# A two-layer pairwise-product kernel: layer 1 with another tile shape, chunk 1 rotated on TensorE, and loads laid out in packed form

### Which function is being tuned?

```python
# x: (512, 40, 32)   W0: (40, 40, 128)   W1: (40, 64, 128)
h0 = relu(einsum('bid,bjd,ijs->bsd', x, x, W0) + b0[None, :, None])
next_hidden, direct0 = h0[:, :64, :], h0[:, 64:, :]
direct1 = relu(einsum('bid,bjd,ijs->bsd', x, next_hidden, W1) + b1[None, :, None])
y = concatenate([direct0, direct1], axis=1).sum(axis=-1)
```

### Which lines change?

- Layer 1's tiles hold 16 rows of h by 8 rows of x. So chunk by chunk `x_copies` has 5 row blocks in place of 10, in two buffers by turns, and `h_copies` has 4 blocks in place of 2. PSUM holds two of the four at a time: ScalarE puts the second two in place once the products with the first two are made. There are still 20 tiles.
- TensorE rotates the rows of chunk 1 too (8 pairs read from `banks`, in place of 4); `x_rot` is loaded for chunks 2 and 3 alone, in two pieces each from an array that the host has laid out by partition. `x_thrice`, the first rows, and both halves of layer 0's weights come from such arrays too, and the weights of the rotated order are masked there and not by ScalarE.
- Every chunk's h spreads by a DMA and ScalarE, but for the first two blocks of chunk 0, which TensorE spreads by one float32 product each in place of two fast ones on a high and a low part.
- Up to four tiles (two pairs) are formed by one VectorE instruction where the new rule of `groups()` allows it. The order of the pairs, their modes (19 native, 29 pool, 8 dve, against 19, 27, 10), the lags and the number of warm-up products (12 against 9) differ.

```diff
...
 K1 = 128
-H_ROWS, X_ROWS = 32, 4
+H_ROWS, X_ROWS = 16, 8
 H_COPIES, X_COPIES = HALF // H_ROWS, F // X_ROWS
+H_BANKS = 2
 T1 = H_COPIES * X_COPIES
 T = T0 + T1
-PAIRS0 = (T0 + 1) // 2
-X_PAIRS = X_COPIES // 2
-PAIRS_OF = ((0, 0), (1, 0), (0, 1), (1, 1), (2, 0), (2, 1), (3, 0), (4, 0), (3, 1), (4, 1))
+PAIRS0, PAIRS1 = (T0 + 1) // 2, T1 // 2
+HALVES = H_COPIES // H_BANKS
+def tiles_of_layer1():
+    made = []
+    for half in range(HALVES):
+        a, b = H_BANKS * half, H_BANKS * half + 1
+        made += [(x, a) for x in range(X_COPIES)] + [(X_COPIES - 1, b)] + [(x, b) for x in range(X_COPIES - 1)]
+    return made
+TILES1 = tiles_of_layer1()
...
-STEADY = "11111111011000"
+ROT_PAIRS = START * PAIRS0
+ROT_BANK = (0, 1, 2, 0, 1, 2, 1, 2)
+STEADY = "11111001111100"
 LAST = "1111111111"
-START_MODES = "NNNN" "DNND"
-CHUNK_MODES = "NPNNNPPNPDPNPP", "NPPDPPPNNPNPNP", "PDPNPPDPPD", "PPNDPPDPPD"
+START_MODES = "NNNN" "NPNP"
+CHUNK_MODES = "NNDNPPPNPDPPPN", "PNDPPPPPNDPPPN", "PNDPPPNDPP", "PNDPPPNDPN"
...
 ACT_LAG, DVE_LAG = 7, 10
-START_ACT_LAG = (1, 2)
+START_ACT_LAG = (4, 6)
+THRICE_AT = {2: 9, 3: 20}
...
-H_LOW_AT, H_COPY_AT = 7, 6
-W0_HI_AT, THRICE_AT = 4, 2
-THRICE_LAG = 5
+ROTATE_AT = {0: (0, 1, 2, 3), 2: (4, 5), 4: (6, 7)}
+H_COPY_AT = 5
+W0_HI_AT = 2
 W1_PIECES = ((0, 4), (4, 10), (10, 14), (14, 20))
-W1_HI_AT = (4, 5, 7, 9)
-W1_LO_AT = (0, 2, 7, 10)
-W0_PIECES = ((0, 2), (2, T0))
-START_LOADS = (
-    (0, "x_thrice", 1), (0, "x_rot", 1, 0), (0, "w1", 0), (0, "x_rot", 1, 1), (0, "x_rot", 1, 2), (0, "x_rot", 1, 3),
-    (0, "x_copies", 0), (0, "w1", 1), (1, "x_copies", 1), (1, "x_copies", 2), (4, "w1", 2), (4, "x_copies", 4),
-    (7, "x_copies", 3), (8, "w1", 3),
-)
-WARM_UPS = 9, 0
+W1_HI_AT = (5, 8, 9, 10)
+W1_LO_AT = (5, 7, 8, 9)
+W0_PIECES = ((0, 2), (2, 4), (4, T0))
+ROT_PIECES = ((0, 4), (4, T0))
+X_PIECES = (((0, 2), (2, 4), (4, 5)),) + (((0, 4), (4, 5)),) * (CHUNKS - 1)
+WARM_UPS = 12
...
 def with_h(c, b):
-    return [g for g, (_, h) in zip(places(1, c), PAIRS_OF) if h == b]
-def with_x(n):
-    return [g for g, (x, _) in zip(places(1, n // X_PAIRS), PAIRS_OF) if x == n % X_PAIRS]
-SINGLES = (5, 6, 7, 9, 11, 12, 13, 15, 18, 19, 20, 21)
-HALVED_AT_ONCE = (14, 15, 16, 18, 19, 23, 27, 30, 40, 44, 48)
+    return [g for g in places(1, c) if any(TILES1[t][1] == b for t in ORDER[g].tiles)]
+def with_x(c, a, e):
+    return [g for g in places(1, c) if any(a <= TILES1[t][0] < e for t in ORDER[g].tiles)]
+def h_placed(c, b):
+    return H_COPIES * c + b + 1
+def finish0_at(c):
+    return places(0, c)[-1] + (ACT_LAG if c >= START else START_ACT_LAG[c])
+def place_at(c, b):
+    if b >= H_BANKS:
+        return with_h(c, b - H_BANKS)[-1]
+    return with_h(c - 1, b + H_BANKS)[-1] if c else None
+def freed_at(c, b):
+    at = place_at(c - 1, b) if c else None
+    return -1 if at is None else at
...
-        if g > ROT_PAIRS and g not in SINGLES and len(before) == 1 and DVE not in (pair.mode, ORDER[g - 1].mode) and \
-                slot(g, "prod") == slot(g - 1, "prod") + 1 and ORDER[g - 1][:2] == pair[:2]:
-            if not pair.layer:
-                before.append(g)
-                continue
-            (x, h), (x_next, h_next) = PAIRS_OF[ORDER[g - 1].tiles[0] // 2], PAIRS_OF[pair.tiles[0] // 2]
-            if (x_next, h_next) in ((x + 1, h), (x, h + 1)):
-                before.append(g)
-                continue
+        first = pair.tiles[0] // 2 % (PAIRS1 // HALVES if pair.layer else PAIRS0)
+        joins = first in ((1, 4) if pair.layer else (1, 3))
+        if g >= ROT_PAIRS and joins and len(before) == 1 and DVE not in (pair.mode, ORDER[g - 1].mode) and \
+                ORDER[g - 1][:2] == pair[:2] and slot(g, "prod") == slot(g - 1, "prod") + 1:
+            before.append(g)
+            continue
...
+        x_copies = sb("x_copies", [128, 2, X_COPIES, CHUNK])
+        h_copies = sb("h_copies", [128, H_COPIES, CHUNK])
...
+            def load_x_thrice(c):
+                sp.dma_start(x_thrice[:K0, c % START, :], thrice_dram[c]).then_inc(x_thrice_loaded[c], 16)
+            def load_x_rot(c, i):
+                a, e = ROT_PIECES[i]
+                sp.dma_start(x_rot[:K0, a:e, :], rot_dram[c - START, :, a:e, :]).then_inc(x_rot_loaded[c - START][i], 16)
+            def load_x_copies(c, i):
+                a, e = X_PIECES[c][i]
+                rows = x_dram[c, a:e, :]
                 src = bass.AP(rows.tensor, rows.offset,
-                              [[0, H_ROWS], [X_COPIES * CHUNK, X_ROWS], [1, 2 * CHUNK]])
-                sp.dma_start(x_copies[:, n % X_PAIRS, :, :], src).then_inc(x_copies_loaded[n], 16)
...
+            sp.dma_start(first_rows, first_dram).then_inc(x_rows_loaded[0], 16)
+            load_x_thrice(0)
             load_w0(0)
-            load_x_thrice(0)
-            load_w0(1)
-            loads = {"x_thrice": load_x_thrice, "x_rot": load_x_rot, "x_copies": load_x_copies, "w1": load_w1}
-            for g, what, *which in START_LOADS:
-                if g:
-                    sp.wait_ge(prod_ready, g)
-            for c in range(CHUNKS - 1):
-                if c + START < CHUNKS:
-                    sp.wait_ge(prod_ready, places(1, c)[0])
-                    load_x_thrice(c + START)
-                for i in range(X_PAIRS):
-                    if c + START < CHUNKS and i < PAIRS0:
-                        sp.wait_ge(prod_ready, max(places(1, c)[i], places(0, c + START - 1)[i] + 1))
-                        load_x_rot(c + START, i)
-                    load_x_copies((c + 1) * X_PAIRS + i)
+            sp.dma_start(x_rows[1], rows_dram).then_inc(x_rows_loaded[1], 16)
+            for i in range(1, len(W0_PIECES)):
+                load_w0(i)
+            load_x_thrice(1)
+            sp.dma_start(pick_h[:], pick_dram).then_inc(pick_h_loaded, 16)
+            load_w1(0)
+            for i in range(len(X_PIECES[0])):
+                load_x_copies(0, i)
+            for i in range(1, len(W1_PIECES)):
+                load_w1(i)
+            sp.wait_ge(prod_ready, PAIRS0)
+            load_x_thrice(START)
+            for i in range(len(ROT_PIECES)):
+                load_x_rot(START, i)
+            for i in range(len(X_PIECES[1])):
+                load_x_copies(1, i)
+            for c in range(START, CHUNKS):
+                if c > START:
+                    sp.wait_ge(prod_ready, places(0, c - 1)[0] + 1)
+                    load_x_thrice(c)
+                    for i, (a, e) in enumerate(ROT_PIECES):
+                        sp.wait_ge(prod_ready, places(0, c - 1)[(e - 1) // 2] + 1)
+                        load_x_rot(c, i)
+                for i, (a, e) in enumerate(X_PIECES[c]):
+                    sp.wait_ge(prod_ready, with_x(c - 2, a, e)[-1] + 1)
+                    load_x_copies(c, i)
...
+            def copy_h(c, b):
+                act.wait_ge(h_made, c + 1)
+                if c and (c > 1 or b >= H_BANKS):
+                    act.wait_ge(h_ready, h_placed(c - 1, b))
+                src = h[H_ROWS * b:H_ROWS * (b + 1), c % 2, :].unsqueeze(1)
+                act.dma_start(h_copies[:, b, :],
+                              src.broadcast_to([H_ROWS, X_ROWS, CHUNK])).then_inc(h_copies_loaded[c][b], 16)
             def finish0(c):
                 act.wait_ge(pair_done, all_done(0, c))
-                if c == 0:
-                    nc.scalar.activation(h_hi, acc0[c][:HALF, :], ACT.Relu, bias=bias_h[:HALF]).then_inc(h_hi_ready, 1)
-                elif c == 2:
-                    act.wait_ge(h_lo_ready, 1)
-                elif c > 2:
+                if c >= 2:
                     for b in range(H_COPIES):
-                        act.wait_ge(h_copies_loaded[c - 3][b], 16)
+                        if c > 2 or b >= H_BANKS:
+                            act.wait_ge(h_copies_loaded[c - 2][b], 16)
                 nc.scalar.activation(h[:, c % 2, :], acc0[c][:HALF, :], ACT.Relu,
                                      bias=bias_h[:HALF]).then_inc(h_made, 1)
                 rows = slice(HALF * (c % 2), HALF * (c % 2 + 1))
                 nc.scalar.activation(direct0[rows, c // 2, :], acc0[c][HALF:, :], ACT.Relu,
                                      bias=bias_direct[rows]).then_inc(direct0_ready, 1)
-                if c == 0:
-                    return
-                act.wait_ge(h_made, c + 1)
-                if c > 2:
-                    act.wait_ge(h_ready, H_COPIES * (c - 1))
-                for b in range(H_COPIES):
-                    src = h[H_ROWS * b:H_ROWS * (b + 1), c % 2, :].unsqueeze(1)
-                    act.dma_start(h_copies[:, c % 2, b, :],
-                                  src.broadcast_to([H_ROWS, X_ROWS, CHUNK])).then_inc(h_copies_loaded[c - 1][b], 16)
...
             def place_h(c, b):
-                act.wait_ge(h_copies_loaded[c - 1][b], 16)
-                act.wait_ge(prod_ready, with_h(c - 1, b)[-1] + 1)
-                nc.scalar.copy(h_bank[:, b, :], h_copies[:, c % 2, b, :]).then_inc(h_ready, 1)
```

(170 more changed lines are left out.)

100 lines of the change are left out of this document (34 added, 66 removed).

### Where does the old version spend its time?

One profiled execution on the slowest core, in us unless ns is written; L12 is line 12 of the kernel. 1 busy time (PEld: TensorE's weight loads), 2 busy tenths in 40 slices (PEclk: granted clock), 3 DMA queues, 4 the chain that ended last, 5 costly groups with the idle time before them and its releaser, 6 DMA issues.

```text
span 113.9 us, 1015 instructions; the slowest of 8 cores (109.3 to 113.9 us)
## 1 busy us (share of the span) xinstructions
PE 100.5 (88%) x307; PEld 64.3 (56%) x307; DVE 78.9 (69%) x68; ACT 55.5 (49%) x69; POOL 72.3 (63%) x38
## 2 busy tenths in 40 slices
PE   4951999999999976953999999999999999999980
PEld 4530444635455554631488765566858887688850
DVE  1035656949990687269979958969999179999402
ACT  5210423845482067044974504994949803786110
POOL 0010570094959609629999920999998999399900
PEclk9996569888988899999599888888888889999999
DMA  1879999999999999930899999217668500000000
GB/s 8 140 224 241 260 256 278 351 395 337 226 252 239 264 255 253 260 117 20 227 291 260 250 283 386 96 47 321 183 125 207 233 0 3 0 0 0 0 0 12
DMA packets 8703, 20.79 MB, mean 183 GB/s; under 512 B 1218, under 2 KB 1538, under 8 KB 8698
## 3 DMA queue, kind: packets, MB, share of 16 engines
q1 hardware_dynamic: 7834, 19.16, 59.2%
q10 hardware_dynamic: 864, 1.57, 5.7%
HBM read 19.11 MB, written 0.05 MB: 168 GB/s over the span
## 4 chain that ended last, share of the span: by engine, by line
PE 50%; DMA 32%; SPq 7%; DVE 7%; issue 1%; ACT 1%; DVEq 0%
DMA x_rot<-rot_dram 32%; PE banks L663 8%; PE banks L682 7%; PE banks L674 7%; PE banks L676 7%; DVE prod L576 4%; PE acc_a L674 4%; PE acc_a L682 4%; PE acc_a L676 4%; PE acc_b L663 4%; SPq L307 2%; PE acc_a L663 2%; PE acc_b L674 2%; PE acc_b L676 1%; PE acc_b L682 1%
## 5 line engine op out<-in xcount | busy, mean ns | idle before, releaser
L387 POOL TENSOR_TENSOR prod_lo<-prod,prod_hi 128x1024 fp32r<-128x1024 f32 (+2 forms) x27 | 61.5, 2311 | 14.8 <-ACT prod_hi L486 14.3
L576 DVE TENSOR_TENSOR prod<-banks,x_copies 128x1024 f32<-128x1024 f32 (+1 forms) x25 | 37.2, 1515 | 2.0 <-PE banks L696 1.5
L486 ACT CAST prod_hi<-prod 128x1024 fp32r<-128x1024 f32 (+2 forms) x27 | 26.9, 1016 | 13.6 <-DVE prod L576 12.2
L663 PE MATMUL acc_a<-prod,w 128*128 128x512 f32 (+1 forms) x38 | 21.0, 701 | 2.4 <-DVE prod L576 2.4
L576 DVE TENSOR_TENSOR prod<-banks,x_rot 120x1024 f32<-120x1024 f32 (+2 forms) x9 | 11.0, 1222 | 9.2 <-DMA x_rot<-rot_dram 5.4
L585 DVE TENSOR_TENSOR prod_lo<-banks,prod_hi 128x1024 fp32r<-128x1024 f32 (+2 forms) x10 | 11.7, 1168 | 7.5 <-PE acc_a L682 3.3
L663 PEld LDWEIGHTS acc_a<-prod,w 128*128 128x128 f32 (+1 forms) x38 | 8.5, 226 | 11.8 <-issue 11.4
L674 PE MATMUL acc_a<-prod_hi,w_hi 128*128 128x512 f32 x28 | 13.7, 489 | 1.6 <-ACT prod_hi L486 1.6
L674 PE MATMUL banks<-prod_hi,w_hi 128*128 128x512 f32 x32 | 14.8, 464 | 0.0
L486 ACT CAST prod_hi<-banks 128x1024 fp32r<-128x1024 f32 (+2 forms) x10 | 9.7, 972 | 8.2 <-DVE banks L576 7.8
L676 PE MATMUL banks<-prod_hi,w_lo 128*128 128x512 f32 x32 | 13.0, 405 | 0.0
(11 more groups left out here) (47 smaller groups left out, 100.9 us busy)
## 6 DMA issues: line engine op xcount, KB each, us to landing
x_copies<-x_dram SPq DMA_DIRECT2D x20, 512.0 KB, 9.4
x_rot<-rot_dram SPq DMA_DIRECT2D x9, 480.0 KB, 10.7
h_copies<-h ACTq DMA_DIRECT2D x6, 256.0 KB, 6.4
x_thrice<-x_dram SPq DMA_DIRECT2D x4, 240.0 KB
w<-w_dram SPq DMA_DIRECT2D x2, 384.0 KB, 10.7
x_rot<-rot_dram SPq DMA_DIRECT2D x3, 240.0 KB, 11.9
w<-w_dram SPq DMA_DIRECT2D x2, 256.0 KB, 10.0
w<-w_ij_dram SPq DMA_DIRECT2D x1, 300.0 KB, 5.3
```

Of the source, the lines that this page charges most:

```text
L387: nc.gpsimd.tensor_tensor(prod_lo[:rows, lo, :nt, :], prod[:rows, 2 * p:2 * p + nt, :], prod_hi[:rows, hi, :nt, :].bitcast(f32), ALU.subtr ...
L486: nc.scalar.copy(prod_hi[:rows, hi, :nt, :], of[:rows, :nt, :]).then_inc(hi_ready, 1)
L576: nc.vector.tensor_tensor(to, first, second, ALU.mult).then_inc(prod_ready, n)
L663: last = nc.tensor.matmul(acc, w[:rows, t, :], prod[:rows, p + e, :], start=first and e == 0, stop=final and e == nt - 1)
```

### What were the times without the change?

| | before |
|---|---|
| time, median of 2 runs | 116.79 us (115.17 and 118.4) |
| time of the profiled execution | 115.72 us |
| its span (slowest core, core 3) | 113.9 us (cores: 109.3 to 113.9) |
| PE busy, share of the span | 100.5 us, 88% |
| DVE busy | 78.9 us, 69% |
| GpSimd (POOL) busy | 72.3 us, 63% |
| ScalarE (ACT) busy | 55.5 us, 49% |
| moved by DMA | 20.79 MB, 8703 packets, mean 183 GB/s |
| chain that ended last, by engine | PE 50%, DMA 32%, SyncE's queue 7%, DVE 7% |

### Did it help?

Change in run time: +3.7%.

The changed kernel is slower: 120.28 us (median of 11 executions, 119.42 to 121.4) against 117.65 us before (10 executions, 115.17 to 119.41). The ratio is 1.037, 95% interval 1.028 to 1.047. Some executions of every kernel are disturbed, the cores of one die having a lower granted clock and most often a longer time: all ratios leave them out (the two medians above do not, so that their quotient is only 1.022), and the profiled execution before is one of them (clock 0.88 on cores 0 to 3 and 0.94 on cores 4 to 7, medians), so that what is read from its clock is checked on its other cores too.

The account below looks back on a forecast made before the run. Loads were taken to bound the kernel until about 50 us, then PE. From 116.8 us, gains of 5.5, 2.5 and 3 less 1.5 us gave 9.5 off; with at most half a microsecond back, about 107.5 us, range 102.5 to 114.

Parts of the forecast that it names:

- PE's contractions stay as they were: Whole kernel: 19 native pairs and 37 cut ones unchanged on PE, so only idle and cold-clock time can be won.
- PE's two waits for products: Until about 50 us: PE's waits of 3.1 and 2.4 us for products go, 5.5 us off.
- Seven rotations more on PE: Added work on PE, set against the gains: an estimated 1.5 us.
- ScalarE's extra work: ScalarE places fourteen blocks of h, not six, at 0.59 us, mostly in slack; at most half a microsecond given back.
- The starved phase: Until about 50 us, bound by loads; should end earlier with x_copies halved from 10.2 MB and one x_rot chunk dropped.
- The wait for x_thrice ahead of the first product: Start of the kernel: DVE's wait of 2.8 us shrinks by about 2.5 us.
- The stretch from 10 to 20 us: Granted clock 0.69 before; fills better and gives back perhaps 3 us.
- GpSimd's two more pairs: GpSimd's queue: two pairs at 2.31 us each, 72 us become 77, still under PE's.
- The strongest way to the other side: The h path: 0.9 us exposed at each of 14 blocks adds 12.6 us, about 120 us; slower given 0.06.

Follow-up runs that it names:

- both edits and one more that had no effect: Changed kernel with h copies issued by SyncE, chunk 3's x_thrice and first x_rot piece ahead, and chunk 1's x_copies issued at 26 us: 113.13 and 112.79 us.
- x_thrice alone: Changed kernel with only chunk 3's x_thrice load issued ahead of chunk 2's x_copies: 119.86 us, ratio 1.034 to the kernel before.

### Why was the prediction wrong?

The forecast was 107.5 us, faster by 8% (its own terms add up to 107.8); the kernel takes 120.3 us and is 3.7% slower.

**The main cause.** The change makes two engines, whose instructions run here in the order in which they are written, hold up the others in the middle of the kernel. First, each chunk's h is spread by four transfers in place of two, and ScalarE issues them in a row: 5.3 to 5.5 us for four, where two had taken 1.2 to 1.75. ScalarE's casts, which feed GpSimd, VectorE and TensorE, wait behind that, three times 4.7 to 4.9 us. Second, and by the runs the larger part, SyncE issues chunk 3's x_thrice and x_rot behind chunk 2's x_copies, which must wait for nearly all of chunk 0's products, so that they are issued from 44.84 us on, after the DMA engines had been partly idle from 36 to 41 us, and ScalarE waits 4.97 us for the first of them. With the copies issued by SyncE alone the ratio to the kernel before fell from 1.037 to 1.015 (interval 1.004 to 1.026); with chunk 3's loads put ahead alone, to 1.006; with both, to 0.983, or 113.07 us against 114.97 us. The gains of 2.2 and 3.1 points add up to nearly the 5.4 of both. The last two numbers rest on one undisturbed execution each, and each ratio is to the kernel before on the same chip, as the changed kernel was not run beside them. But the spans of all cores agree, 108.0 to 111.3 us with both and 116.2 to 118.4 us without, and with both edits and one more that had no effect the time was 113.13 and 112.79 us. Two more transfers a chunk given to the kernel before made it 2.1% slower (0.9 to 3.3%), in part perhaps by their traffic.

The Trainium skill, "Perfetto Trace Analysis", section "DMA Instruction — HWDGE (DVE, Sync)", says that the profiled span of such an instruction is the wait for, and the work of, making its descriptors, not the movement of the data, and that the sequencer is free only after it; the trace agrees, in that ScalarE's next cast starts at 44.81 us, when the four issues that began at 39.23 end. The Trainium skill, "DMA: Bandwidth & Descriptors", section "Issuing engines are not separate DMA queues", calls the time to initiate a transfer usually small beside the transfer; here it is not small, 5.3 to 5.5 us for four transfers, where one transfer of h lands after a median of 6.2 us.

**Step by step.**

- *PE's contractions stay as they were, so that only idle time and time at the low clock can be won.* Right for the busy time, 100.6 us after 100.5. But the sum then counted only the idle time that goes, and none that comes. PE was busy for 13.4 us from 30 to 50 us, after 18.4, and for 17.2 us from 60 to 80 us, after 20. Over the whole span its idle time grew by 4.4 us, which is the loss.
- *PE's two waits for products, 5.5 us, go.* They went (the longest such wait left is 0.4 us), but longer ones came: PE waits 5.3 us for ScalarE's casts, after 1.6, and 5.2 us for GpSimd's low parts, which wait for the same casts.
- *Seven rotations more on PE, an estimated 1.5 us.* By the profile a rotation takes 0.40 us (median of 14), so that seven are 2.8 us at most. They fall between 6 and 16 us, before the waits that decided the time.
- *ScalarE's extra work is mostly slack, for which half a microsecond is given back.* This is the step that failed first. It priced the blocks that ScalarE places (14 at 0.59 us, which is right) and not the transfers that ScalarE issues. These do not count as busy, so the 49% of ScalarE's busy share did not show them; the rows of its queue before, 1.2 to 1.75 us for two, did. For the other half of the cause, the place of chunk 3's loads in SyncE's queue, the sum had no term at all, and putting them ahead alone took away 3.1 of the 3.7 points of the loss.
- *The starved phase ends earlier, as x_copies is halved and x_rot is a chunk shorter.* Right for the DMA engines and wrong for VectorE. Traffic fell from 20.79 to 16.07 MB and the engines were fully occupied until about 35 us, after 48, though from 20 to 30 us they moved only 229 GB/s after 345. The two copies of h for chunk 0's second half, new in this version, were issued from 19.22 us on and landed about 13 and 17 us later. VectorE stood idle for 12 us between 26 and 48 us (2.5, 2.1, 1.3, 1.0 and 5.1 us in turn), and the 22nd of 56 pairs was made at 50.8 us, against 50.9 before. The last and longest of these waits is the first of ScalarE's three issue stretches; the first is for a cast behind ScalarE's wait of 3.8 us for chunk 2's x_thrice. Holding back chunk 1's 1.25 MB of x_copies did not shorten the waits for loads and for copies of h. Which load does crowd them, and why the rate is lower, stays open.
- *The wait for x_thrice ahead of the first product shrinks by 2.5 us.* Right: the first product starts 3.3 us earlier, and waits 0.9 us for TensorE's rotation and no longer for x_thrice.
- *The stretch from 10 to 20 us fills better and its clock rises.* Right in the mechanism: the granted clock there is 1.00 after 0.69, that is 2.4 GHz throughout and no longer partly 1.2. But the row it was read from was the lowest of eight: on the other cores of the same execution the clock before was 0.70 to 1.00, and 1.00 on three of them; after, it is 0.95 to 1.00 on all. The gain was used up by the waits above before 50 us, and where PE then starved, from 40 to 50 us, its clock was 0.67 (0.66 to 0.96 over the eight cores).
- *GpSimd's two more pairs cost nothing as long as it stays under PE.* Right for this kernel: with two of its pairs made native the ratio was 1.033 after 1.037. With both standstills gone GpSimd works 54 us without a gap. It may then be what keeps the rest of the forecast from coming, from 113 us to 107.5; no run tested that.
- *The strongest way to the other side: each block of h waits for products and is placed behind casts, 0.9 us exposed at each of 14.* The path of h was rightly suspected, the mechanism was not right, and that its 120 us is the measured time is luck. VectorE waited once for a placed block of h, 1.3 us, and ScalarE twice for one to land, 6.2 us together; what cost time was issuing their transfers, and loads that this step does not name. The 6% given to a slower kernel were too few.

### What carries over to other kernels?

Count the transfers that a compute engine issues as time of that engine, and read that time from the rows of its queue with the same number of transfers in a row: 0.6 us each for two did not hold for four. A shorter crowded phase of the DMA engines is no gain by itself; ask what the engine that starves is waiting for. Where loads share one in-order queue, go through it load by load and ask what each waits for; a load that is needed soon must not stand behind one whose buffer comes free late. And when two standstills overlap, taking one away may show little, as here with x_thrice alone (0.3 points), or may double the other (ScalarE's wait for x_thrice grew from 4.97 to 10.07 us when SyncE issued the copies of h): test them together before dropping the theory.

### What was not expected of the hardware?

Four transfers of 256 KB from SBUF to SBUF, issued in a row, held the issuing queue for 5.0 to 6.0 us, on SyncE as on ScalarE, while two held it for 1.2 to 2.0 us, over all cores of both kernels. The shape may have a part in it: these four copied 16 rows 8 times over, and four that copied 32 rows 4 times over took 3.0 to 4.4 us. Of one such four, the first took 0.55 us and the last 1.77 us; the longest issue of all was 2.44 us. With the DMA engines equally occupied from 20 to 30 us, 229 GB/s moved in the changed kernel and 345 GB/s in the one before (225 to 242 and 320 to 350 over the eight cores); from 10 to 20 us there was no such difference (242 to 275 and 236 to 264). No run here tells which of the new layouts costs the rate.
